# Adder convolutions and attention on one core: the quad without a VectorE add moves from last to third place in a slot

**Profiler page.** The page is one execution under the profiler, slowest core; times in us unless marked ns, Lnnn a source line. Parts: engine busy times, 40 slices in busy tenths (PEclk is TensorE's granted clock), DMA queues, the critical chain, the costliest instruction groups (busy, mean ns, idle before and its releaser), DMA issues.

```text
span 26081.8 us, 438710 instructions
## 1 busy us (share of the span) xinstructions
PE 21378.2 (82%) x168343; PEld 7352.2 (28%) x168474; DVE 21110.4 (81%) x17833; ACT 20805.1 (80%) x20197; POOL 19593.1 (75%) x17886
## 2 busy tenths in 40 slices
PE   7778888888888888888888888888888765699999
PEld 1212222222222222222222222222222211377777
DVE  9999999999999999999999999999999700111111
ACT  8879999999999999999999999999998999400000
POOL 8999999999999999999999999999999600000000
PEclk9999999999999999999999999999999988899999
DMA  0000000000000000000000000000000000100000
GB/s 9 1 2 2 2 4 2 4 2 4 2 4 2 4 2 4 2 4 2 4 2 4 2 4 2 4 2 4 2 3 2 3 1 1 30 6 6 6 6 5
DMA packets 170813, 99.08 MB, mean 4 GB/s; under 512 B 137774, under 2 KB 155950, under 8 KB 168654
## 3 DMA queue, kind: packets, MB, share of 16 engines
q1 hardware_dynamic: 168302, 69.85, 1.2%
q0 software_dynamic: 352, 0.07, 0.0%
HBM read 44.66 MB, written 16.86 MB: 2 GB/s over the span
## 4 chain that ended last, share of the span: by engine, by line
POOL 36%; DVE 28%; PE 15%; issue 12%; ACT 7%; POOLq 0%; DMA 0%; DVEq 0%; ACTq 0%; SPq 0%
POOL arena L537 36%; DVE arena L892 22%; PE xps L1183 9%; ACT arena L659 7%; PE acc L1193 4%; DVE arena L819 4%; PE acc L1018 2%; DVE arena L806 1%; PE acc L1167 0%; DVE xps L864 0%; PE e_ps L1138 0%; DVE arena L818 0%; ACT arena L673 0%; POOLq L531 0%; DVE arena L840 0%
## 5 line engine op out<-in xcount | busy, mean ns | idle before, releaser
L537 POOL TENSOR_SCALAR arena<-arena 128x1024 f32<-128x1024 f32 x17856 | 19578.8, 1172 | 1064.4 <-PE acc L1018 1019.5
L892 DVE SCALAR_TENSOR_TENSOR arena<-xps,arena 128x992 f32<-128x992 f32 (+1 forms) x16000 | 18715.1, 1249 | 208.9 <-POOL arena L537 190.9
L659 ACT ACTIVATE arena<-arena 128x1024 f32 (+1 forms) x16384 | 17175.3, 1139 | 1609.8 <-PE e_ps L1031 1598.9
L1018 PE MATMUL acc<-arena 128*32 128x512 f32 x83456 | 10087.0, 610 | 3398.0 <-DVE arena L892 3392.5
L1031 PE MATMUL e_ps<-arena 128*32 128x512 f32 x65536 | 8083.9, 612 | 856.6 <-ACT arena L659 850.0
L1018 PEld LDWEIGHTS acc<-arena 128*32 128x32 f32 x83456 | 2419.7, 111 | 10629.6 <-DVE arena L892 6282.4
L1031 PEld LDWEIGHTS e_ps<-arena 128*32 128x32 f32 x65536 | 2051.1, 112 | 6331.3 <-issue 4291.2
L673 ACT ACTIVATE arena<-arena 128x1024 f32<-128x1024 f32 x3008 | 3259.3, 1143 | 237.1 <-PE acc L1018 237.0
L729 ACT ACTIVATE arena<-xps 128x512 f32<-128x512 f32 x512 | 306.3, 598 | 3211.2 <-PE xps L1183 3211.2
L956 DVE COPY arena<-xps 128x512 f32<-128x512 f32 x512 | 354.1, 692 | 2907.2 <-PE xps L1183 2907.2
L1183 PE MATMUL xps<-arena 128*128 128x512 f32 (+3 forms) x8192 | 2323.2, 436 | 20.5 <-issue 19.1
(11 more groups left out here) (136 smaller groups left out, 1793.1 us busy)
## 6 DMA issues: line engine op xcount, KB each, us to landing
arena<-in_x SPq DMA_DIRECT2D x32, 512.0 KB, 5.5
arena<-tokens_after_attention SPq DMA_DIRECT2D x17, 512.0 KB, 4.0
arena<-padded_filters SPq DMA_DIRECT2D x32, 256.5 KB, 4.7
arena<-arena SPq DMA_DIRECT2D x16, 512.0 KB, 6.3
tokens_after_attention<-arena SPq DMA_DIRECT2D x16, 512.0 KB, 4.6
out<-arena SPq DMA_DIRECT2D x16, 512.0 KB, 3.7
arena<-in_L_ffn_M_phi_plus SPq DMA_DIRECT2D x16, 256.0 KB, 3.5
arena<-in_L_ffn_M_phi_minus SPq DMA_DIRECT2D x16, 256.0 KB, 4.5
```

Of the source, the lines that this page charges most:

```text
L537: last = v.tensor_scalar(slot_tile(un, s, q, grp).rearrange("p (h w) -> p h w", h=H), tap_of(src, p.base[q]), BIG, nw[:, c, p.base[q], o:o ...
L659: last = nc.scalar.activation(tring[:, (r % TRING) * GROUPS + j, :], kT[:, bass.ds(at, HW)], ACT.Tanh, bias=qT[:, bass.ds(at + (tile * P + ...
L892: last = v.scalar_tensor_tensor(here(t), there(xbuf(xk)), nw[:, c, tap, o:o + 1], here(t), ALU.max, ALU.add)
L1018: last = mm(acc[ROWS * grp:ROWS * (grp + 1), k * BANK:(k + 1) * BANK], hot, slot_tile(un, s, q, grp)[:, k * BANK:(k + 1) * BANK], start=Fa ...
```

**Old kernel.**

| | before |
|---|---|
| median of three runs | 26034.04 us |
| profiled execution, its own time | 26083.62 us |
| its span | 26081.8 us |
| TensorE matmul busy | 21378.2 us, 82% |
| VectorE busy | 21110.4 us, 81% |
| ScalarE busy | 20805.1 us, 80% |
| GpSimd busy | 19593.1 us, 75% |
| chain that ended last, by engine | GpSimd 36%, VectorE 28%, TensorE 15%, issue 12%, ScalarE 7% |

**Task.**

```python
# x: 16 images, 128 channels, 32 x 32; w: 128 x 128 x 3 x 3
def adder2d(x, w):                       # a convolution of absolute differences
    out[n, co, h, w] = -sum_k |patch(x)[n, k, h, w] - w[co, k]|
out = relu(bn(adder2d(x, w1)));  out = bn(adder2d(out, w2))
x = relu(out * squeeze_gate(out) + x)
t = tokens(x)                            # 1024 tokens of 128 channels for each image
h = tanh(q[:, :, None] + k[:, None, :] + bh)   # additive attention, all pairs
e = exp(h @ Wa - max);  only the three diagonals of e are kept
t = t + attention(layernorm(t))
t = t + spectral_filters(layernorm(t))
```

**Change tried.** The order of the quads in a steady slot changes. Each quad keeps its two taps, and the tiles that ScalarE makes stay the same two of the quad of tap 8. That quad is now third, and the two quads after it are the ones that VectorE adds to last. GpSimd, VectorE, ScalarE and TensorE all take their order and their waits from this plan. The tanh quads stay behind the first four quads of the slot, so the third one now stands right behind the quad without an add, and the fifth quad, after which no tanh quad stands, is one with an add. The two tiles of ScalarE still come in its own order after the slot's second tanh quad. The three first units use the other plan and stay as they are.

```diff
-STEADY = Plan((0, 2, 5, 6, 8), ((), (), (), (), (0, 1)), (4, 1, 7, 3, None))
+STEADY = Plan((0, 2, 8, 5, 6), ((), (), (0, 1), (), ()), (4, 1, None, 7, 3))
```

**Predicted.** It took GpSimd, its tiles plus waits, to pace the steady units. It named 87 us after scores and 116 us at half a chance at unit starts, and predicted 26130 us (25980 to 26280) without spelling out the sum.

**Outcome.** New time over old: 1.0065, so slower.

The changed kernel takes 26194.33 us (26167.12 to 26225.10) against 26034.04 us: the ratio is 1.0065, with an interval of 1.0051 to 1.0080. It is slower by about 160 us. Run again later, beside the kernel before, it gave 1.0063 (1.0046 to 1.0080). The profiled execution went from 26083.62 us to 26225.1 us, its span from 26081.8 to 26223.3 us.

The account below looks back on a forecast made before the run.

Parts of the forecast that it names:

- later releases after the scores: After each score inside a unit, TensorE frees the fourth relu quad up to 2.7 us late: 1 us more waiting, 87 us.
- the starts of units: GpSimd may write four more tiles while VectorE stands, then wait about 4 us longer in 29 units: 116 us, half a chance.
- at each score VectorE stands still until GpSimd has filled the ring: At a score's last VectorE instruction, three elements wide: it takes 5.40 us and ends where GpSimd's run ends.
- the ring: The quads GpSimd fills and TensorE frees; when full, GpSimd idles behind TensorE, 1019.5 us before the change.
- an earlier read-out of the sums: At a unit's start, the read-out that delays GpSimd's first quad (2.10 us wait) comes 2 to 4 us sooner.
- GpSimd's tiles and waits make up the time: In the steady units GpSimd sets the pace: a stretch lasts as long as its tiles plus its waits.

**Why the prediction was right on the time and missed the main cause.**

A unit below is one convolution of one image, in 32 slots. A score is a short VectorE job at slots 0, 8, 16 and 24 of it, and to stand is to be counted busy without finishing. Ratios are against the kernel before.

- **Direction and size.** It said 26130 us in a range of 25980 to 26280, slower by 0.4%; measured were 26194.33 us and 0.65%. It had two losses: 87 us for later releases after the scores, and half a chance of 116 us at the starts of units. It does not say how these make the 96 us that it added. The first was there in part, the second was not, and the largest loss was in neither. So the near hit was in good part luck.
- **The main cause** is the clamp of the residual, an instruction in which VectorE takes the maximum with zero of a 128x1024 tile in SBUF, once for each image. In the old order it took 1.7 us in most images; in the new one it stood until GpSimd paused, 10.1 us. TensorE, ScalarE and then GpSimd stood behind one of them 7.95, 7.74 and 9.11 us. In the profiled executions twenty steady units grew by 121 us, and 78 us of that lie in the ten stretches between two scores that hold the clamp. With the clamp reading PSUM in place of SBUF the ratio fell from 1.0065 to 1.0032, though a form in SBUF whose clamp still stood gave 1.0039. With one operand of another small VectorE product in PSUM as well, that of the attention weights, it fell to 1.0003; that this product stood in the timed runs is inferred. The stronger evidence is the clamp put in a second time in the old order: it stood 10.0 us and cost 154 us by itself.
- **The step that failed** is the list of the places at which VectorE stands: "at each score VectorE stands still until GpSimd has filled the ring" was right, but the scores were the only such place in the sum, and every other VectorE instruction that touches only SBUF was put at nothing without a reason. In their place the runs showed the clamp, at 9.2 us for each stand (units of 679.2 us with it and 670.0 without it in one execution).
- **The later releases after the scores.** "After each score inside a unit I estimate 1 us more waiting; about 87 of them make 87 us." In the changed kernel each stretch after such a score grew by 0.84 us, and in a second profile of it by 0.57. New waits of 1.0 to 1.2 us do appear, for instance 1.22 us at the fourth quad of slot 17, while the stand at the scores of slots 16 and 24 shrank from 11.3 to 10.8 us and the one at slot 8 of the clamp's units grew from 7.8 to 9.5. So this step was near in size, and the waits are of the kind that it named; but nothing was run that takes the later releases away alone, so that they are the cause of this part is argued and not shown. With the clamp and the product both using PSUM the orders differ by only 19.9 us, in units that are 4.4 us longer (670.1 against 665.7) and 4.4 us shorter (654.3 against 658.7) by turns. The shorter ones gain 5.3 us where the score at slot 8 no longer stands; this hides the later releases and does not disprove them.
- **The start of a unit.** It gave half a chance that an earlier read-out of the sums makes GpSimd write four more tiles while VectorE stands, 116 us. The read-out came 1.45 us sooner, not 2 to 4: 4.9 us after the score's start in place of 6.4 us (10764.66 to 10769.59; 10713.20 to 10719.58). But GpSimd still stopped at the first quad, for 0.57 us in place of 2.10, and the stand there went from 6.94 to 6.40 us. The stretch from there to the next score, in the units without the clamp, fell by 0.8 us. It is a small gain.
- **What was right** is the reading that GpSimd's tiles and waits make up the time: its tiles took 42 us less and its idle time grew by 182, and the span grew by 141.5. The question that was not put is which other VectorE instructions can stand as the end of a score does.
- **Why the clamp stands in the new order** is open. In both orders it comes in a run of GpSimd, so the run alone does not decide. In the old order that run had 5 us to go, and the clamp still got in after 1.7 us, at the end of a tile; the GpSimd tile behind it then took 1.63 us in place of about 1.12. What differs is the moment. In images three to fourteen of the old order, in two kernels, the clamp began within 0.03 us of the start of a GpSimd tile, and took 1.64 to 1.72 us in all 24 cases. In images two to fourteen of the new order, in two profiles, it began 0.28 to 0.39 us into a tile and stood in 21 cases; in 5 it began at 0.21, 0.23 or 0.40 us and took 1.3 to 1.5. That the moment is the cause is not shown: in the fifteenth image of the new order it began within 0.02 us of a start and stood 12.6 us. Moving the two adds of the box sums away from the start of the unit left the clamp at 10.2 us, so it isn't their stop.

**What to carry to other kernels.**

Where GpSimd streams without a pause, list the VectorE instructions that touch only SBUF and look at how long each takes beside GpSimd: some can stand until GpSimd next waits, whatever their own size, and a change of order far from them can turn a short one into a long one. Give such an instruction one operand in PSUM if there is room, or place it where GpSimd waits anyway. Look for the lines whose mean changed, however few they are: here sixteen instructions that took 96 us more brought the largest part of the loss. And when a repair takes the loss away, see whether the parts went or only their sum.

**What the runs showed of the hardware that was not expected.**

- A VectorE instruction with one tile operand in SBUF stood 10.12 us behind GpSimd, the same work with two in SBUF 10.58 us, and a product 24 elements wide 9.29 us; read from PSUM the clamp took 1.22 us while GpSimd ran on. With GpSimd done, in the last image, the clamp took 0.69 us from SBUF. The Trainium skill says in SBUF — State Buffer, Who interferes with whom, that VectorE and GpSimd share a port pair as an exclusive lock, and that a VectorE instruction with two SBUF inputs, against a GpSimd one that reads SBUF, or one in a two-port mode contends for it. The trace agrees for two inputs, with these numbers; in which mode the clamp with one input ran, no row says.
- The same section says that whoever issues first has the pair for the whole instruction and the other blocks. Here VectorE stood much longer than one GpSimd tile of about 1.1 us: to the end of the run, nine tiles on. In this the measurement decides: back-to-back GpSimd instructions often left VectorE no opening, though not always, as the 1.7 us of the old order show.
- Not every VectorE instruction that touches only SBUF stands: the sum that ends a score's product (L818, a reduction of 128x384) took at most 0.56 us in all 128 cases of each profile, and a scaling of 128x1 (L849) at most 0.16 us.
- A profiled execution and the timed ones of the same kernel differed by some 90 us (26059.12 against 26150.10 to 26166.59) in one form, the new order with only the clamp reading PSUM, by some 31 us in the old order of that form, and by under 20 us with the product's operand in PSUM too.
